# Graph network layer: picking node rows with float32r matmuls, one edge group in 11 instead of 14

## The diff under test

The table is split into two float32r parts (the upper bits, by a mask, and the rest) in place of three bf16 parts, so a picked tile takes two matmuls with a float32r one-hot matrix. Of the one-hot matrices, every third is written by VectorE as float32r into the ring, from source numbers held in a PSUM bank; the other two thirds are matched as before from 2-byte numbers into two bf16 buffers, and ScalarE copies them as float32r into the ring, which has seven slots. GAP goes from 14 to 11, so 33 groups are picked in place of 26. The ring and the parts lie over other tensors, so `abs_dst` is stored to HBM at the beginning and loaded again at the end of the second stage, and `one_hot` is cleared later. In VectorE's step the matches come ahead of `add_gathered`.

```diff
-GAP = 14
-RING = 6
+GAP = 11
+RING = 7
+DIRECT = 3
+HIGH_BITS = -4096
...
+    def direct_to(order):
+
+        return -(-order // DIRECT)
+
+    def copied_to(order):
+        return order - direct_to(order)
...
+        p_high = sb_over("p_high", x_base, [P, NT, C], F32R)
+        p_low = sb_over("p_low", agg_base, [P, NT, C], F32R)
+        src_16 = agg[:, 0, NT * C:NT * C + GE // 2].bitcast(I16)
...
+        node_hot_c = sb_over("node_hot_c", abs_base, [P, 2, GE], F32R)
+        match_bf = sb_over("match_bf", abs_base + 2 * GE * 4, [P, 2, GE], BF16)
...
+        node_hot_a = sb_over("node_hot_a", hot_base, [P, 3, GE], F32R)
+        rest_base = next_base()
+        node_hot_b = sb("node_hot_b", [P, RING - 5, GE], F32R)
+        high_now = sb_over("high_now", rest_base, [P, LC], F32)
+        node_hot = [node_hot_a[:, i, :] for i in range(3)] + [node_hot_b[:, i, :] for i in range(RING - 5)] + [node_hot_c[:, i, :] for i in range(2)]
...
-                wait(sp, src_ready, j)
+                wait(sp, src_ready, 2 * j)
                 sp.dma_start(src_all, src[n * GE:(n + 1) * GE].partition_broadcast(P)).then_inc(src_row_in, 16)
...
                     load_sources(0)
+                    sp.dma_start(abs_dram, abs_dst[:, :, :].rearrange("p g k -> p (g k)")).then_inc(abs_out, 16)
                 for j in range(1, len(PICKED)):
-                    if (PICKED[j] - GAP) // H - 3 == c:
+                    if (PICKED[j] - GAP) // H - 1 == c:
...
+                sp.dma_start(abs_dst[:, :, :].rearrange("p g k -> p (g k)"), abs_dram).then_inc(abs_in, 16)
                 store_rest()
...
-                pe.wait_ge(node_hot_ready, order + 1)
+                if order % DIRECT == 0:
+                    pe.wait_ge(node_direct, direct_to(order) + 1)
+                else:
+                    pe.wait_ge(node_copied, copied_to(order) + 1)
                 if order == 0:
                     pe.wait_ge(low_ready, LTURNS)
-                for i, part in enumerate(parts_of(a)):
-                    last = pe.matmul(pick_bank, part, node_hot[:, order % RING, :], start=(a == 0 and i == 0), stop=False)
+                    pe.wait_ge(high_ready, LTURNS)
+                pe.matmul(pick_bank, p_high[:, a, :], node_hot[order % RING], start=(a == 0), stop=False)
+                last = pe.matmul(pick_bank, p_low[:, a, :], node_hot[order % RING], start=False, stop=False)
                 last.then_inc(node_hot_used, 1)
...
             def spread_sources(j):
 
                 act.wait_ge(src_row_in, 16 * (j + 1))
-                wait(act, node_hot_ready, (j - 1) * NT)
-                act.activation(src_16[:, j % 2, :].rearrange("p (k g) -> p k g", k=K),
-                               src_all.rearrange("p (g k) -> p k g", k=K), ACT.Copy).then_inc(src_ready, 1)
+                wait(act, node_matched, copied_to(j * NT))
+                wait(act, node_direct, direct_to(j * NT))
+                rows = src_all.rearrange("p (g k) -> p k g", k=K)
+                act.activation(src_16.rearrange("p (k g) -> p k g", k=K), rows, ACT.Copy).then_inc(src_ready, 1)
+                act.activation(src_bank.rearrange("p (k g) -> p k g", k=K), rows, ACT.Copy).then_inc(src_ready, 1)
+
+            def copy_match(order, j, a):
+
+                if order % DIRECT == 0:
+                    return
+                i = copied_to(order)
+                if i == 0:
+                    act.wait_ge(abs_out, 16)
+                act.wait_ge(node_matched, i + 1)
+                wait(act, node_hot_used, order - RING + 1)
+                act.activation(node_hot[order % RING], match_bf[:, i % 2, :], ACT.Copy).then_inc(node_copied, 1)
 
             def split_high(i):
 
-                wait(act, low_ready, i)
-                act.activation(high_parts(i)[0], x_sb[:, i * LT:(i + 1) * LT, :].rearrange("p t c -> p (t c)"), ACT.Copy).then_inc(high_ready, 1)
-
-            def split_mid(i):
-
-                act.wait_ge(rest_ready, i + 1)
-                act.activation(high_parts(i)[1], x_sb[:, i * LT:(i + 1) * LT, :].rearrange("p t c -> p (t c)"), ACT.Copy).then_inc(mid_ready, 1)
+                act.wait_ge(low_ready, i + 1)
+                act.wait_ge(p_out, 16 * LTURNS)
+                act.activation(p_high[:, i * LT:(i + 1) * LT, :].rearrange("p t c -> p (t c)"), high_now[:, :], ACT.Copy).then_inc(high_ready, 1)
 
             act.wait_ge(vec_in, 16 * 6)
             keep_eT(0)
             for n in range(GROUPS):
                 if n + 1 < GROUPS:
                     keep_eT(n + 1)
+                for block_next in blocks_of(n + 1):
+                    copy_match(*block_next)
                 keep_z(n)
-                if n < SPLIT_STEPS:
-                    (split_high, split_mid)[n % 2](n // 2)
+                if n < SPLIT_STEPS and n % 2 == 1:
+                    split_high(n // 2)
...
             def match_nodes(order, j, a):
 
                 if a == 0:
-                    dve.wait_ge(src_ready, j + 1)
-                wait(dve, node_hot_used, order - RING + 1)
-                dve.tensor_scalar(node_hot[:, order % RING, :], src_16[:, j % 2, :], node_id[:, a:a + 1], None, ALU.is_equal).then_inc(node_hot_ready, 1)
-
-            def split_rest(i):
+                    dve.wait_ge(src_ready, 2 * (j + 1))
+                if order == 0:
+                    dve.wait_ge(abs_out, 16)
+                if order % DIRECT == 0:
+                    wait(dve, node_hot_used, order - RING + 1)
+                    dve.tensor_scalar(node_hot[order % RING], src_bank, node_id[:, a:a + 1], None, ALU.is_equal).then_inc(node_direct, 1)
+                else:
+                    i = copied_to(order)
+                    wait(dve, node_copied, i - 1)
+                    dve.tensor_scalar(match_bf[:, i % 2, :], src_16, node_id[:, a:a + 1], None, ALU.is_equal).then_inc(node_matched, 1)
+
+            def split_low(i):
 
                 chunk = x_sb[:, i * LT:(i + 1) * LT, :].rearrange("p t c -> p (t c)")
-                dve.wait_ge(high_ready, i + 1)
-                dve.wait_ge(p_out, 16 * LTURNS)
-                dve.tensor_tensor(chunk, chunk, high_parts(i)[0], ALU.subtract).then_inc(rest_ready, 1)
-
-            def split_low(i):
-
-                chunk = x_sb[:, i * LT:(i + 1) * LT, :].rearrange("p t c -> p (t c)")
-                dve.wait_ge(mid_ready, i + 1)
-                dve.wait_ge(rest_ready, i + 1)
-                dve.tensor_tensor(low_part[:, i * LC:(i + 1) * LC], chunk, high_parts(i)[1], ALU.subtract).then_inc(low_ready, 1)
+                wait(dve, high_ready, i)
+                dve.tensor_scalar(high_now[:, :].bitcast(I32), chunk.bitcast(I32), HIGH_BITS, None, ALU.bitwise_and).then_inc(high_masked, 1)
+                dve.wait_ge(high_masked, i + 1)
+                dve.tensor_tensor(p_low[:, i * LT:(i + 1) * LT, :].rearrange("p t c -> p (t c)"), chunk, high_now[:, :],
+                                  ALU.subtract).then_inc(low_ready, 1)
+
+            def clear_one_hot():
+
+                dve.wait_ge(node_hot_used, len(PICKED) * NT)
+                dve.memset(one_hot[:, :, :, :, :].rearrange("p n g k w -> p (n g k w)"), 0.0).then_inc(hot_cleared, 1)
...
                     add_counts(n - 1)
                 if n + 1 < GROUPS:
                     count_hot(n + 1)
+                for block_next in blocks_of(n + 1):
+                    match_nodes(*block_next)
                 if n > 0 and n - 1 not in PICKED:
                     add_gathered(n - 1)
-                for block_next in blocks_of(n + 1):
-                    match_nodes(*block_next)
                 if n > 0:
                     statistics(n - 1)
-                if n < SPLIT_STEPS:
-                    (split_rest, split_low)[n % 2](n // 2)
+                if n < SPLIT_STEPS and n % 2 == 0:
+                    split_low(n // 2)
+                if n == LOOPED:
+                    clear_one_hot()
                 if n == LOOPED + 1:
                     gather_looped()
                 if LOOPED + 2 <= n < LOOPED + 6:
```

More of the change, by code:

```diff
@@ L22 @@
 F32 = mybir.dt.float32
+F32R = mybir.dt.float32r
 BF16 = mybir.dt.bfloat16
@@ L139, in gnn_kernel @@
     inv_dram = nc.dram_tensor("inverse_counts", [PARTS * COLS], F32, kind="Internal").ap()
+    abs_dram = nc.dram_tensor("abs_dst_dram", [P, GROUPS * K], F32, kind="Internal").ap()
     base_dram = nc.dram_tensor("base_row_dram", [BLK * P], I32, kind="Internal").ap()
@@ L144, in sb, with sb_over, next_base @@
             return ctx.enter_context(nc.sbuf_tensor(name, shape, dt))
+        def sb_over(name, base, shape, dt):
+            return nc.alloc_sbuf_tensor_at(name, shape, dt, offset=base)
+        def next_base():
+            return -(-nc.sbuf_base // 32) * 32
         def sem(name):
@@ L157, in gnn_kernel @@
         iota = sb("iota", [P, SWIN])
-        w1_sb = sb("w1_sb", [P, 2 * C])
-        w2_sb = sb("w2_sb", [P, 2 * C])
+        w_all = sb("w_all", [P, 2, 2 * C])
+        w1_sb, w2_sb = w_all[:, 0, :], w_all[:, 1, :]
```

(32 more changed lines are left out.)

## The program it belongs to

```python
def _L0_gnn_ref(x, edge_index, edge_attr, ...):
    row, col = (edge_index[0], edge_index[1])
    h = jnp.concatenate([x[row], edge_attr], axis=1)
    h = h @ w1.T + b1
    h = jax.nn.elu(batchnorm(h, bn1_w, bn1_b))
    s = jax.ops.segment_sum(h, col, num_segments=n)
    cnt = jax.ops.segment_sum(jnp.ones((h.shape[0],), h.dtype), col, num_segments=n)
    agg = s / jnp.maximum(cnt, 1.0)[:, None]
    out = jnp.concatenate([x, agg], axis=1) @ w2.T + b2
    return jax.nn.elu(batchnorm(out, bn2_w, bn2_b))
h = jnp.maximum(_layernorm(x, axis=-1), 0.0)
x = x + _L0_gnn_ref(h, edge_index, edge_attr_128, ...)
```

## Where the time went without the edit

| | |
|---|---|
| time, median of 3 runs | 2383.99 us (2382.89 to 2384.43) |
| the profiled execution | 2387.94 us, span 2386.0 us |
| busy: PE (TensorE) | 2140.9 us, 90% |
| busy: DVE (VectorE) | 1540.8 us, 65% |
| busy: ACT (ScalarE) | 847.1 us, 36% |
| busy: POOL (GpSimd) | 1649.7 us, 69% |
| chain that ended last | POOL 57%, issue 19%, PE 17%, DVE 2%, DMA 2%, ACT 2% |
| of it, the gather `edge_buf` L645 of POOL | 54% |

### One profiled run, no edit

The page is one execution under the profiler, slowest core; times in us unless marked ns, Lnnn a source line. Parts: engine busy times, 40 slices in busy tenths (PEclk is TensorE's granted clock), DMA queues, the critical chain, the costliest instruction groups (busy, mean ns, idle before and its releaser), DMA issues.

```text
span 2386.0 us, 52335 instructions
## 1 busy us (share of the span) xinstructions
PE 2140.9 (90%) x14381; PEld 1316.7 (55%) x14381; DVE 1540.8 (65%) x3829; ACT 847.1 (36%) x1301; POOL 1649.7 (69%) x1701
## 2 busy tenths in 40 slices
PE   5698999999998999999999999999996799999996
PEld 5354555545454555555455544555553688888873
DVE  6665665656555656565565655565555688888886
ACT  5422222222222322222222222222222355555554
POOL 5777777777777777777777777777777455555543
PEclk8799999999999999999999999999998799999997
DMA  6454554554554555455455555455544677777741
GB/s 188 157 175 163 177 177 164 177 178 165 177 177 159 167 176 176 164 177 177 164 177 178 169 173 178 159 170 172 175 159 147 225 254 243 249 252 244 235 163 54
DMA packets 176231, 430.07 MB, mean 180 GB/s; under 512 B 36618, under 2 KB 64650, under 8 KB 176023
## 3 DMA queue, kind: packets, MB, share of 16 engines
q1 hardware_dynamic: 129496, 332.75, 40.1%
q0 software_dynamic: 46240, 94.69, 13.8%
q10 hardware_dynamic: 288, 0.26, 0.0%
HBM read 318.71 MB, written 108.86 MB: 179 GB/s over the span
## 4 chain that ended last, share of the span: by engine, by line
POOL 57%; issue 19%; PE 17%; DVE 2%; DMA 2%; ACT 2%; DVEq 1%; POOLq 0%; SPq 0%; ACTq 0%
POOL edge_buf L645 54%; PE ps L857 8%; PE ps L868 5%; POOL edge_buf L678 3%; PE ps L878 1%; DMA edge_buf<-p_table,src_idx 1%; PE ps L795 1%; PE ps L932 1%; PE ps L933 0%; PE ps L821 0%; DVE edge_buf L1100 0%; DVEq L1283 0%; DMA x_sb<-in_x 0%; PE ps L810 0%; ACT edge_buf L1085 0%
## 5 line engine op out<-in xcount | busy, mean ns | idle before, releaser
L645 POOL DMA_INDIRECT edge_buf<-p_table,src_idx x1445 | 1379.3, 955 | 450.5 <-issue 438.1
L821 PE MATMUL ps<-agg,x_sb 128*128 128x512 bf16 x2184 | 651.5, 380 | 0.0
L999 ACT ACTIVATE edge_buf<-ps,vecs 128x512 f32<-128x512 f32 x391 | 268.5, 687 | 1060.5 <-PE ps L795 1054.7
L1169 DVE TENSOR_TENSOR edge_buf<-edge_buf,ps 128x512 f32<-128x512 f32 x365 | 250.7, 687 | 509.2 <-ACT edge_buf L999 255.6
L821 PE MATMUL ps<-agg 128*128 128x512 bf16 x1638 | 542.5, 381 | 10.3 <-ACT edge_buf L999 9.8
L1176 DVE TENSOR_SCALAR agg<-agg,node_id 128x512 bf16<-128x512 int16 x1274 | 405.6, 374 | 15.4 <-PE ps L821 10.1
L795 PE MATMUL ps<-edge_buf,wT 128*128 128x512 f32 x730 | 412.5, 647 | 0.0
L678 POOL TENSOR_SCALAR edge_buf<-edge_buf,bn_k 128x1024 f32<-128x1024 f32 x196 | 233.9, 1194 | 215.8 <-PE ps L857 202.2
L810 PEld LDWEIGHTS ps<-ident,edge_buf 128*128 128x128 f32 x1445 | 174.7, 145 | 375.3 <-DMA edge_buf<-p_table,src_idx 263.8
L810 PE MATMUL ps<-ident,edge_buf 128*128 128x128 f32 x1445 | 232.4, 285 | 135.5 <-DMA edge_buf<-p_table,src_idx 134.6
L821 PEld LDWEIGHTS ps<-agg,x_sb 128*128 128x128 bf16 x2184 | 214.2, 98 | 194.6 <-issue 1.4
(11 more groups left out here) (114 smaller groups left out, 1374.2 us busy)
## 6 DMA issues: line engine op xcount, KB each, us to landing
edge_buf<-in_edge_attr SPq DMA_DIRECT2D x130, 768.0 KB
z_edges<-edge_buf SPq DMA_DIRECT2D x130, 768.0 KB
edge_buf<-z_edges SPq DMA_DIRECT2D x130, 768.0 KB, 4.2
win_rows<-p_table SPq DMA_DIRECT2D x1920, 0.5 KB
edge_buf<-p_table,src_idx POOLq DMA_INDIRECT x1445
agg<-in_src SPq DMA_DIRECT2D x26, 256.0 KB, 3.6
p_table<-x_sb SPq DMA_DIRECT2D x7, 448.0 KB, 2.7
agg<-inverse_counts SPq DMA_DIRECT2D x31, 101.0 KB, 5.3
```

The costliest lines, as they stand in the source:

```text
L645: pool.indirect_dma_start(out=g_buf[0:rows, r % U, k * C:(k + 1) * C], out_offset=None, in_=p_dram[:, :], in_offset=bass.IndirectOffsetOnA ...
L821: last = pe.matmul(pick_bank, part, node_hot[:, order % RING, :], start=(a == 0 and i == 0), stop=False)
L999: act.activation(z_buf[:, n % EB, 0:edges], bank[:, 0:edges], ACT.Identity, bias=vecs[:, 5:6]).then_inc(saved, 1)
L1169: dve.tensor_tensor(line, line, g_bank[r % 2][:, 0:edges], ALU.add).then_inc(z_saved, 1)
```

## On the chip

The kernel now needs 1.6% less time.

The changed kernel takes 2348.03 us (2343.48 to 2350.93) against 2384.21 us of the kernel before in the same comparison: a ratio of 0.9841, 95% interval 0.9829 to 0.9854. That is 36 us less by the medians, and 38 us by the ratio. The profiled execution took 2350.93 us, with a span of 2349.1 us against 2386.0 us.

The account below looks back on a forecast made before the run. The prediction took GpSimd's gathers to bound the second stage, with TensorE close behind. From 2384 us it took 35 us for the gathers and added 3 us for the reload, giving 2352, stated as 2353 us, range 2343 to 2376 us.

Parts of the forecast that it names:

- 28 gathers: Second stage, GpSimd: seven more picked groups take 28 gathers off the path, 7 x 5.02 = 35 us less.
- A float32r matmul of 512 columns: Second stage, TensorE: float32r was taken to stream at the bf16 rate, 0.23 us a matmul.
- The rival that the prediction named: TensorE: float32r matmul at half of float32's 1.10 us, 6.7 us a group, near 3,130 us; any slowdown over 0.2%: chance 0.18.
- TensorE's room: Second stage: TensorE needs 3.9 us a group against 4.57 us, keeping up while a matmul takes under 0.31 us.
- all handshakes: Second stage: match, copy and matmul handshakes leave less slack; a few microseconds were allowed for them.
- other work: Second stage, TensorE: 1.84 us of a group's 4.26 us is work other than the picking matmuls.
- busy times a group for the kernel before: Second stage before the change: TensorE 4.26 us, VectorE 2.77 us, ScalarE 1.33 us a group.
- VectorE and ScalarE: Second stage after the change: VectorE takes 3.6 us and ScalarE 3.1 us a group, and both fit.
- The match that reads PSUM: Second stage, VectorE: a third of the 4.45 matches a group take about 0.69 us each.
- The reload of the destinations: Turn to the third stage: reloading the 0.8 MB of destinations may cost up to 3 us.

## Afterwards

### Why the prediction was right

**What made the kernel faster is seven picked groups more, that is 28 gathers fewer on GpSimd.** GpSimd issues the four gathers of a regular group at 1.26 us each without waiting for anybody, and this sets the pace of the second stage. The prediction took off 28 gathers, 7 x 5.02 = 35 us, and the stretch from the first to the last gather became 33.5 us shorter. With everything else of the change kept and one group in 14 picked again, the kernel took 2379.1 us, 0.9975 of the kernel before, where the changed kernel is at 0.9841: 32 of the 38 us of that comparison belong to the picked groups.

**A float32r matmul of 512 columns costs nearly what a bf16 one costs.** The prediction took this for granted, with 0.23 us; the starts lie 0.234 us apart, against 0.217 us for bf16. The rival that the prediction named, half of the float32 product's time and a kernel near 3,130 us, did not come (by its own 6.7 in place of 4.57 us a group, 391 groups make about 3,180 us). It is two matmuls a tile in place of three that make the room: with three bf16 matmuls and one group in 11, the kernel took 2440.0 us (2525.2 us when the early load of the source numbers also blocked the queue of the stores), and GpSimd waited 37.7 us in 1000 us for TensorE.

**TensorE's room was mis-sized.** The prediction gave TensorE 3.9 us a group against the gather's 4.57 us, and said that it keeps up as long as a matmul takes under 0.31 us. Take a period of 11 groups, one of them picked: 3.9 us a group is 43 us, against the gather's 50.2 us. From 626.0 to 923.8 us TensorE never waited for gathered rows, so the six periods there are its own (window, length; busy us of PE, PEld, DVE, ACT, POOL; granted clock):

```profile
626.00:923.80 297.80, 275.36 (x1489) 197.88 (x1489) 238.39 (x552) 203.78 (x341) 225.68 (x237) 0.95 0.55 175
```

They take 297.8 / 6 = 49.6 us each, 45.9 us of it busy and 3.7 us waiting. The room was 1%, not 15%. Three things were left out or too small:

- The wait at each change of picked group, 3.7 us a period, for ScalarE to copy the finished picked group out of its PSUM bank. The prediction had only a few microseconds for all handshakes in the whole kernel; here this wait comes to 64.4 us in 1000 us, in 20 places.
- The clock of TensorE. Its granted clock was 0.95 in this stretch and 1.00 in the kernel before. The missing 5% of 49.6 us is about 2.5 us a period, an estimate of the most that the slow clock can have cost.
- The work itself at the full clock, 43.7 instead of 42.8 us: 98 matmuls at 0.234 us, ten regular groups with 1.93 us of other work and a picked one with about 1.5 us, where the prediction had 1.84 us for all. The 1.93 us are read from the starts of two steps of the kernel after that have ten float32r matmuls between them, 4.27 - 10 x 0.234:

```profile
1190.14 0.27 PE L854 MATMUL ps<-hot_bf,ones_bf 128*128 128x48 bf16 x4
...
1194.41 0.27 PE L854 MATMUL ps<-hot_bf,ones_bf 128*128 128x48 bf16 x4
```

With one group in 10 the kernel took 2414.4 us, 66 us more. That the predicted time came out all the same, with 0.6 us of room a period where 7 us were said, is luck: the knee had just not been reached.

The prediction's busy times a group for the kernel before are a little low too. It divides 277.2 us by 65.1 groups, but at its own pace of 4.66 us 300 us hold 64.4 groups, which makes 4.31 and not 4.26 us for TensorE, and 2.80 and 1.35 us for VectorE and ScalarE.

**VectorE and ScalarE** were sized rightly in sum: 3.6 and 3.1 us a group were said, and 300 us hold 65.7 groups after the change, so 239.26 / 65.7 = 3.64 and 203.86 / 65.7 = 3.10 us were measured. The match that reads PSUM took 0.745 us, not 0.69 us. That ScalarE shares the work is needed with this form of match: with all matrices made by VectorE from PSUM the kernel took 2488.3 us, with VectorE busy for 93% of the stretch.

**The reload of the destinations** was given up to 3 us and cost nothing that shows: from the first instruction of the third stage to the end it is 519.0 us against 520.1 us. The wait of GpSimd just before it became 2.3 us shorter, which no step had. These two account for the time lying a little under the 2353 us predicted: 33.5 + 2.3 + 1.1 = 36.9 us between the profiled spans, in place of 35 - 3 = 32 us.

What stays open is the 6 us that remain with one group in 14. The profile of that kernel has gathers of 952 instead of 955 ns and a third stage of 516.1 instead of 520.1 us, and no run told why. Whether the ring of seven and the new order in VectorE's step are needed at one group in 11 was not tried either.

### What to carry to other kernels

Moving work from the engine that sets the pace to another gained nearly its time there (33.5 of 35 us), as long as the other engine's period stayed under the first one's. So compare whole periods of the loop, including the wait where one unit of work hands over to the next and the clock behind that wait, and not only the work: here 43.7 us of work in a period of 50.2 us looked comfortable, 49.6 us with the hand-over was at the edge, and one step further cost 66 us. When a one-constant experiment is far off its number, look first for a queue whose order depended on that constant: here a load placed by the distance of the picked groups held back the stores behind it and cost 85 us.

### What the runs showed that was not expected

**The chain's shares by engine mislead when two engines run at one pace.** In the changed kernel it goes through GpSimd in one stretch and through TensorE in another. The chain of waits by line, 900 to 1200 us and 600 to 900 us (L666 is the gather, the lines of PE are its matmuls):

```profile
by line: POOL edge_buf L666 73.5%; issue 23.4%; PE ps L816 0.9%; PE ps L845 0.8%; PE ps L846 0.8%; PE ps L831 0.4%; PE ps L805 0.3%; PE ps L854 0.1%
```

```profile
by line: PE ps L845 24.1%; PE ps L846 23.2%; PE ps L816 18.1%; PE ps L831 7.5%; PE ps L805 7.4%; issue 4.8%; POOL edge_buf L666 2.6%; PE ps L854 2.2%; ACT ps L1033 2.2%; DMA edge_buf<-p_table,src_idx 1.8%; DVE match_bf L1217 1.6%; DVE node_
```

TensorE has 45% of the chain over the whole span, which reads as if it were the new bound. GpSimd's waits say otherwise: 1.5 us of 1000 us for TensorE, in five places of 0.3 us. The chain changes over at such a place:

```profile
908.78 0.94 POOL L666 DMA_INDIRECT edge_buf<-p_table,src_idx  x1 [0.30 <-issue]
910.03 0.94 POOL L666 DMA_INDIRECT edge_buf<-p_table,src_idx  x1 [0.30 <-PE ps L831]
```

The gather at 910.03 us comes 0.30 us behind the one before it, and so does every other one from 300 to 1300 us (790 such gaps are put down to nobody, the longest 0.3 us). So TensorE delayed it by nothing that shows.

**The hand-over between picked groups is a chain through three engines.** The timeline of the kernel after around one such place, ScalarE, then VectorE, then TensorE:

```profile
1168.75 1.07 ACT L1033 ACTIVATE ps<-w_all 128x512 f32<-128x512 int32 x1
...
1170.89 1.15 ACT L1044 ACTIVATE node_hot_a<-match_bf 128x512 fp32r<-128x512 bf16 x2 [0.56 <-DVE match_bf L1217]
1172.08 0.63 ACT L1044 ACTIVATE node_hot_b<-match_bf 128x512 fp32r<-128x512 bf16 x1
1172.62 0.67 ACT L1024 ACTIVATE edge_buf<-ps,vecs 128x512 f32<-128x512 f32 x1
```

```profile
1169.85 0.75 DVE L1213 TENSOR_SCALAR node_hot_a<-ps,node_id 128x512 fp32r<-128x512 f32 x1 [3.07 <-ACT ps L1033]
```

```profile
1168.87 0.60 PE L805 MATMUL ps<-ident,edge_buf 128*128 128x128 f32 x4
1173.34 0.50 PE L845 MATMUL ps<-node_hot_a,p_high 128*128 128x512 f32 x1 [3.87 <-ACT edge_buf L1024]
...
1174.62 0.63 PE L846 MATMUL ps<-node_hot_a,p_low 128*128 128x512 f32 x1
1175.05 0.63 PE L845 MATMUL ps<-node_hot_b,p_high 128*128 128x512 f32 x1
1175.47 0.63 PE L846 MATMUL ps<-node_hot_b,p_low 128*128 128x512 f32 x1
```

ScalarE spreads the next group's source numbers twice (into SBUF and PSUM), VectorE waits 3.07 us for them, ScalarE has to copy the first three matches before it comes to the finished picked bank (L1024), and TensorE waits 3.87 us for that bank. In the kernel before, which has two buffers for the source numbers where this one has one and spreads them once, the same wait was small from 300 to 1300 us:

```profile
PE ps L821 <- ACT edge_buf L999: 6.3, 15, 0.5
```

Which of the differences makes it 64.4 us was not tried. Behind the wait TensorE's clock falls as well: from 1174.62 us on the float32r matmuls start 0.43 us apart, where they are 0.234 us apart elsewhere. The granted clock around another such place (window, length; busy us of PE, PEld, DVE, ACT, POOL; granted clock):

```profile
1566.00:1568.00 2.00, 2.00 (x17) 1.46 (x16) 0.00 (x0) 1.93 (x3) 1.39 (x3) 1.00 0.50 176
1568.00:1572.00 4.00, 0.45 (x5) 0.21 (x3) 3.17 (x7) 3.64 (x7) 3.09 (x4) 0.81 0.23 57
1572.00:1576.00 4.00, 4.00 (x10) 3.09 (x10) 3.25 (x9) 2.68 (x5) 3.09 (x4) 0.50 0.75 259
1576.00:1580.00 4.00, 4.00 (x22) 2.70 (x21) 1.75 (x6) 1.71 (x4) 3.09 (x4) 0.83 0.44 144
```

After a stretch with 0.45 us of work in 4 us the clock is at 0.50 of full speed, 1.2 of 2.4 GHz, while TensorE is busy without a break. The Trainium skill states in "TensorE: Matmul & The Clock Gate", What's actually happening, that the throttled state is the default and that activity releases it; the trace agrees: the clock fell in the idle stretch, and after work without a break it was at 0.83 in the next 4 us. In the four stretches of 300 us from 300 to 1500 us the granted clock is 0.96, 0.95, 0.97 and 0.95, where it was 1.00, 0.99, 1.00 and 1.00 before. That is most of what takes the mean of the whole span from 0.972 to 0.945, in a kernel whose TensorE is hardly less busy; a few of the slow stretches lie behind a wait for gathered rows instead.
